# Graph attention, layer 2: another placing of the second head's values and of one pass's block end

### What does this kernel compute?

```python
h = relu(layernorm(x))                              # (4096, 128)
W1h, W2h, W3h = (h @ W.T + b).reshape(n, 2, 64)     # for W1, W2, W3
s1 = einsum('nhc,hc->nh', W1h, a1)
s2 = einsum('nhc,hc->nh', W2h, a2)
e = leaky_relu(s1[:, None, :] + s2[None, :, :], 0.2)
e = where(adj[:, :, None] == 1, e, NEG)
att = softmax(e, axis=1)
x = x + einsum('ijh,jhc->ihc', att, W3h).reshape(n, 128)
```

### What does the change do?

The eight products of the second head start at units 13, 15, 17, ... 27 instead of 8, 11, 14, ... 29, each with its high half three units and its low half four units later, as before. Pass 1 (the second pass) had a placing of its own for the block end of pass 0: ScalarE's copies in its unit 1 after two sign pieces, VectorE's two sums right after unit 0. It now takes the placing of all later passes: the copies in unit 2 after one sign piece, the first sum inside unit 1, the second behind it, and the other five steps later.

```diff
-STEPS_AT = ((1, 1.5, 2, 2.5, 3, 4, 4.5, 5, 5.5, 6.5, 7, 7), (0, 0, 0.5, 1, 1.5, 2.5, 4), (0.5, 1, 1.5, 2, 2.5, 3.5, 5))
+STEPS_AT = ((1, 1.5, 2, 2.5, 3, 4, 4.5, 5, 5.5, 6.5, 7, 7), (0.5, 1, 1.5, 2, 2.5, 3.5, 5))
...
-OTHER_HEAD = tuple(range(8, 32, 3))
+OTHER_HEAD = tuple(range(13, 29, 2))
...
-SUMS_AT = (2, 1, 2)
-SIGN_LEAD = (1, 2, 1)
+SUMS_AT = (2, 2)
+SIGN_LEAD = (1, 1)
...
         def scalar_unit1(act, p, g):
-            form = 1 if p == 1 else 2
-            if g == SUMS_AT[form] and p > 0:
-                lead = SIGN_LEAD[form]
+            if g == SUMS_AT[1] and p > 0:
+                lead = SIGN_LEAD[1]
...
             def pass1(p):
 
-                at, earlier = STEPS_AT[1 if p == 1 else 2], (block_of(p - 1), head_of(p - 1))
+                at, earlier = STEPS_AT[1], (block_of(p - 1), head_of(p - 1))
```

### What did one profiled run look like?

The page is one execution under the profiler, slowest core; times in us unless marked ns, Lnnn a source line. Parts: engine busy times, 40 slices in busy tenths (PEclk is TensorE's granted clock), DMA queues, the critical chain, the costliest instruction groups (busy, mean ns, idle before and its releaser), DMA issues. The chain is left out here.

```text
span 559.3 us, 16160 instructions
## 1 busy us (share of the span) xinstructions
PE 521.2 (93%) x6482; PEld 477.8 (85%) x6482; DVE 494.5 (88%) x903; ACT 434.9 (78%) x617; POOL 22.8 (4%) x28
## 2 busy tenths in 40 slices
PE   5769999999999999999964999999999999999994
PEld 4448888888888888888853998999999999999994
DVE  4799999999999999999569999999999979799883
ACT  0769996777868695956268999999898979799850
POOL 1300001010101010101010000000000000000000
PEclk9889999999999999999995999999999999999998
DMA  8998599999999999995414653544555365636010
GB/s 277 302 358 269 173 330 405 356 356 352 392 343 386 324 407 352 398 338 215 152 40 124 218 190 115 187 155 120 185 152 180 134 200 150 227 116 190 3 40 21
DMA packets 73423, 129.09 MB, mean 231 GB/s; under 512 B 6616, under 2 KB 14488, under 8 KB 73368
## 3 DMA queue, kind: packets, MB, share of 16 engines
q1 hardware_dynamic: 68632, 125.95, 64.8%
q10 hardware_dynamic: 4736, 2.36, 1.6%
HBM read 109.38 MB, written 18.91 MB: 229 GB/s over the span
## 5 line engine op out<-in xcount | busy, mean ns | idle before, releaser
L431 PE MATMUL banks<-xy,mask 128*128 128x130 f16 x4096 | 245.5, 220 | 1.6 <-DVE mask L412 1.6
L431 PEld LDWEIGHTS banks<-xy,mask 128*128 128x128 fp8e4 x4096 | 242.6, 98 | 2.1 <-DVE mask L412 1.5
L460 PE MATMUL banks<-xy,mask 128*128 128x258 f16 x2048 | 232.2, 274 | 4.9 <-DVE mask L368 4.3
L460 PEld LDWEIGHTS banks<-xy,mask 128*128 128x128 fp8e4 x2048 | 200.0, 98 | 36.2 <-issue 5.5
L300 ACT ACTIVATE sign<-edge,nfc 128x1024 int8<-128x1024 f32 x201 | 211.8, 1136 | 0.0
L267 ACT ACTIVATE sign<-f1bc,nfc 128x512 int8 (+1 forms) x256 | 160.6, 718 | 0.0
L350 DVE TENSOR_SCALAR edge<-raw 128x2048 uint8<-128x2048 int32 x64 | 78.0, 1221 | 0.2 <-issue 0.2
L489 ACT ACTIVATE tb<-banks,uvcur 128x258 f32<-128x258 f32 x32 | 15.1, 472 | 57.8 <-PE banks L460 57.8
L360 DVE SCALAR_TENSOR_TENSOR mask<-edge,sign 128x512 int32<-128x512 int32 x64 | 43.6, 681 | 1.9 <-ACT sign L267 0.8
L368 DVE SCALAR_TENSOR_TENSOR mask<-edge,mask 128x512 int32<-128x512 int32 x64 | 43.8, 684 | 0.1
L397 DVE TENSOR_SCALAR sign<-edge,nfc 128x1024 int8<-128x1024 f32 x55 | 40.8, 743 | 0.0
(11 more groups left out here) (140 smaller groups left out, 277.5 us busy)
## 6 DMA issues: line engine op xcount, KB each, us to landing
raw<-in_adjT SPq DMA_DIRECT2D x64, 1024.0 KB, 7.4
codes<-edge SPq DMA_DIRECT2D x64, 256.0 KB, 7.4
f1bc<-codes SPq DMA_DIRECT2D x32, 512.0 KB, 3.6
featT<-codes SPq DMA_DIRECT2D x32, 512.0 KB, 3.6
edge<-f_rows SPq DMA_DIRECT2D x8, 512.0 KB, 4.8
x<-in_x ACTq DMA_DIRECT2D x4, 512.0 KB, 11.2
featT<-in_inlayer2T SPq DMA_DIRECT2D x4, 512.0 KB, 8.1
result<-x SPq DMA_DIRECT2D x3, 512.0 KB, 5.1
```

Of the source, the lines that this page charges most:

```text
L431: mm = nc.tensor.matmul(bank[k][:, 130 * kind:130 * kind + 130], mask1(g, kind)[:, c], v[:, G * g + j, hh, kind, :, :], start=False, stop= ...
L460: mm = nc.tensor.matmul(sums(L, k, 0)[kind], mask_of(L, g, kind, 0)[:, c], v[:, t, 0, kind, :, :], start=begin, stop=end)
```

### How fast was the old version?

| what | before |
|---|---|
| median of 3 runs | 562.8 us (562.7 to 563.23) |
| the profiled execution, its own time | 561.06 us |
| the profiled execution, span | 559.3 us |
| granted TensorE clock, mean | 0.975 |
| TensorE matmul busy | 521.2 us (93%) |
| VectorE busy | 494.5 us (88%) |
| ScalarE busy | 434.9 us (78%) |
| matmuls of layer 2 (L431), 4096 | 245.5 us busy |

### What was expected?

The prediction took TensorE to set the end in layer 2. It added 0.4 us at the first boundary and 0.9 at the third, 1.3 us rounded down for slack, giving 564.0 us, range 562.2 to 565.2.

### Did it help?

Change in run time: +0.26%.

The changed kernel takes 563.3 us (median of 18 runs, 562.03 to 565.65) against 562.52 us for the kernel before in the same measurement (18 runs). The ratio is 1.0026, 95% interval 1.0015 to 1.0037: slower by 0.8 to 2.1 us. The ratio is not that of the two medians, which are 0.8 us apart; the means of the same runs are 1.3 us apart. In the profiled executions the span went from 559.3 to 560.7 us.

What follows compares the result with a forecast made beforehand.

Steps and rivals of the forecast that it cites:

- VectorE's bill of 31.7 us each for passes 2 and 3, with four products and four low halves: VectorE, passes 2 and 3: 4.9 us of products and low halves, 22.6 masks, 4.2 block end; 31.7 us a pass.
- the start-to-start prices of the prediction: VectorE, unit with a sign piece: 1.14 + 0.66 + about 1.14, some 2.9 us; each further step about 0.6.
- TensorE's 30.8 us a pass: Passes 2 and 3: TensorE needs 30.8 us a pass, against 31.7 us for VectorE.
- VectorE's lead shrinks from some 3 us at unit 17 to about 1 at unit 24: Units 17 to 24: denser products and low halves cut VectorE's lead over TensorE from some 3 us to about 1.
- The third boundary costs 0.6 us for the first sum and 0.3 for the second, 0.9 together: Start of pass 3: first sum behind unit 25's first mask, so TensorE waits about 0.6 + 0.3 us.
- By the next boundary the products have ended and the lead is back: Boundary after pass 3: products over, VectorE's lead restored; no further cost was added to the sum.
- The first boundary: pass 1 starts 1.6 us later, unit 9 0.4 us later: After pass 0: later copies and sums delay pass 1 about 1.6 us; 1.31 us gap vanishes; unit 9 +0.4 us.
- The rival: the missing early products give VectorE enough lead for both boundaries: Units 8 to 12 without products: both boundaries free, 1.31 us gap gone, 561.6 us; no chance of its own stated.
- The total: Whole kernel: 0.4 + 0.9 = 1.3 us slower, rounded down for slack; 564.0 us predicted.

### Why was the prediction right, and where its mechanism was not?

**The cause.** The changed kernel is slower because VectorE has more work in pass 2 than TensorE takes for a pass. From its second sum in pass 2 to that in pass 3 VectorE took 31.60 us (369.98 to 401.58 us), with four products and four low halves in it and no wait; TensorE needs about 30.5 us for a pass. Before the change the same stretch of VectorE took 30.52 us (369.63 to 400.15 us), with three of each. The two ends of the stretch in VectorE's timelines, first of the kernel before, then of the changed one:

```profile
369.63 0.70 DVE L518 TENSOR_TENSOR acc<-banks,tb 128x520 f32<-128x520 f32 x1
...
400.15 0.69 DVE L518 TENSOR_TENSOR acc<-banks,tb 128x520 f32<-128x520 f32 x1
```

```profile
369.98 0.69 DVE L517 TENSOR_TENSOR acc<-banks,tb 128x520 f32<-128x520 f32 x1
...
401.58 0.69 DVE L517 TENSOR_TENSOR acc<-banks,tb 128x520 f32<-128x520 f32 x1
```

The difference ends as waiting of TensorE: pass 2 took 31.53 us instead of 30.57. With the products in every third unit but everything else as changed, pass 2 took 30.51 us and the kernel's median was 561.44 us against 562.65 us for the changed kernel beside it. The smaller part, 0.29 us, arises at the first pass boundary, where ScalarE's copies and VectorE's sums come later, the sums behind masks. With that later block end alone the kernel lost 0.38 us over seven passes of layer 2, and with the moved products alone 0.43 us; together they lose 1.32, mostly because each alone removes or shortens the same wait of 1.31 us at unit 9, and it can be removed only once.

The chain of waits of the changed kernel from 370 to 404 us shows it without a calculation: it runs through VectorE's instructions, one behind the other, and only 4.0% of it is matmuls of L430, where in the kernel before, in the same window, 96% of it is TensorE's matmuls. (35.7% of the changed kernel's chain is "issue", time between those instructions in which no wait shows.) A part of it (start, us, what):

```profile
386.66 0.68 DVE x L557
387.34 0.61 DVE raw L792
387.95 0.61 DVE xy L800
388.56 1.14 DVE mask L407
389.70 0.07 DVE sign L396
```

*VectorE's bill of 31.7 us each for passes 2 and 3, with four products and four low halves.* For pass 2 the total was right, 31.60 measured, with two small misses that cancel: masks and sign pieces took 22.90 us instead of 22.6, and the block end 3.82 instead of 4.2. For pass 3 it was wrong: from unit 24 on only two products are left beside four low halves, and VectorE took 30.51 us (401.58 to 432.09 us). One unit in the changed kernel, from VectorE's timeline, bears out the start-to-start prices of the prediction, 1.14, 0.66 and 1.14 us for the masks and the sign piece and about 0.6 for each further step:

```profile
387.26 0.69 DVE L792 TENSOR_TENSOR raw<-vals,E 128x520 f32<-128x520 f32 x1
387.87 0.69 DVE L800 SCALAR_TENSOR_TENSOR xy<-xy,raw 128x520 f16<-128x520 f16 x1
388.48 1.22 DVE L407 SCALAR_TENSOR_TENSOR mask<-featT,sign 128x1024 int32<-128x1024 int32 x1
389.62 0.75 DVE L396 TENSOR_SCALAR sign<-edge,nfc 128x1024 int8<-128x1024 f32 x1
390.28 1.22 DVE L411 SCALAR_TENSOR_TENSOR mask<-featT,mask 128x1024 int32<-128x1024 int32 x1
```

*TensorE's 30.8 us a pass.* A little high: the prediction's own 26.6 us for seven units gives 30.4 for eight, and before the change pass 3 took 30.52 and pass 2 30.57. VectorE's surplus in pass 2 is therefore 1.1 us and not 0.9.

*VectorE's lead shrinks from some 3 us at unit 17 to about 1 at unit 24.* Right. The second mask of unit 17 ended 2.8 us before TensorE could start that unit and that of unit 24 ended 1.1 us before; in the kernel before it was 2.9 and 2.7 us.

*The third boundary costs 0.6 us for the first sum and 0.3 for the second, 0.9 together.* The total was near, its two terms were not: pass 2 became 0.96 us longer, with a wait of 0.81 us at the first sum, and the second sum cost 0.05 us (from the first bank group of pass 3 to the fifth 2.31 us instead of 2.26). That they add up to nearly the forecast is luck. The step that failed is the place given for the loss, that the first sum stands behind unit 25's first mask. With that sum moved ahead of the mask the wait near 400 us went, pass 2 fell to 30.56 us, and pass 3 rose to 31.55 us through late masks; nothing was gained. The boundary was where VectorE's lead ran out, not what used it up.

*By the next boundary the products have ended and the lead is back.* Pass 3 did cost nothing more (30.57 us, as before within 0.05), but the lead was not back. At that boundary VectorE took the first sum without a wait, where in the kernel before it had waited 1.27 us for ScalarE's copy. The changed kernel's VectorE, then that of the kernel before:

```profile
429.68 0.70 DVE L517 TENSOR_TENSOR acc<-banks,tb 128x520 f32<-128x520 f32 x1
```

```profile
428.26 0.70 DVE L518 TENSOR_TENSOR acc<-banks,tb 128x520 f32<-128x520 f32 x1 [1.27 <-ACT tb L507]
```

Pass 3 cost nothing because VectorE's 30.51 us there just match TensorE's pass. The lead came back one boundary later, with a wait of VectorE of 3.55 us at 460.20 us.

*The first boundary: pass 1 starts 1.6 us later, unit 9 0.4 us later.* Right in size. The start of pass 1 moved from 336.17 to 337.90 us, which is 1.61 us counted from layer 2's start, the wait of 1.31 us at unit 9 vanished, and unit 9 started near 342.3 us, 0.4 us later; passes 0 and 1 together are 0.29 us longer. But the prediction put the delay down to ScalarE's late copies, and they are the smaller part. In the changed kernel the first sum, behind unit 9's first mask, waited only 0.31 us for the copy; by that, about 1.3 of the 1.61 us would be left to VectorE's order if the copy came in time (an estimate from this trace). And copies made early did not help: with the copies put back early and the sums left late, pass 0 took 35.12 us instead of 33.98, since the sum waits for unit 9's mask, the mask for a sign piece, and the sign piece then stood behind the copy. That kernel measured 1.0051 (1.0030 to 1.0071) of the time before.

*The rival: the missing early products give VectorE enough lead for both boundaries.* They did give it a lead at the second boundary, where VectorE waited 2.5 us for ScalarE's copy (its timeline, changed kernel):

```profile
367.57 0.70 DVE L517 TENSOR_TENSOR acc<-banks,tb 128x520 f32<-128x520 f32 x1 [2.50 <-ACT tb L506]
```

That wait is the end of the lead: VectorE cannot take the first sum before TensorE has finished the banks, so what it is ahead by then is lost. At unit 17 its lead was 2.8 us, against 2.9 in the kernel before, so the heavy stretch started from the same place. This is why work moved out of passes 0 and 1 did not pay for work moved into pass 2.

The total: 1.3 us expected from the terms, 1.32 us in the traces of layer 2, and 1.5 us by the ratio (0.0026 of 562.5 us; 0.8 to 2.1). The prediction said 564.0 us, and the median was 563.3 us; the kernel before stood at 562.52 rather than 562.8 us in that measurement, and the two medians differ by 0.8 us where 1.2 was forecast.

The Trainium skill bears on two points. "PSUM — Partial Sum Buffer", section "🎯 Summary: rules for kernel authors", has it that reads of PSUM beside running matmuls go to a different bank, each bank guarded by a semaphore. The trace agrees: all eight banks are in use, each sum frees four of them, and the first matmul of pass 1 starts 0.14 us behind the end of the first sum, the fifth bank group 0.06 us behind the end of the second. "Perfetto Trace Analysis", section "Optimization Strategy", says that the most-contended engine can change from one regime of a kernel to another. The trace agrees: over the whole span VectorE is busy 88% and TensorE 93%, but in pass 2 of the changed kernel (368.48 to 400.01 us) VectorE is busy 31.50 us and TensorE 30.73, and it is VectorE that the chain runs through.

What stays open: the kernel with products in every third unit is 0.25 us above before in the trace but measured 0.9988 (0.9975 to 1.0001). The last section looks at one candidate, a late clock of TensorE; no run shows that it is the reason.

### What carries over to other kernels?

When secondary work is spread over a pipeline, add up the helper engine's start-to-start times for each stage and compare them with what the bounding engine needs for that stage: 31.6 us against 30.5 us cost 1.0 us here, although the average over the layer had not changed. A lead that the helper has won counts only up to the next point where it must wait for the bounding engine, such as the emptying of PSUM. And before a wait is blamed on the order of instructions at the place where it shows, move that order: if the loss turns up a pass later, as it did here, look at the amount of work.

### What did the runs show of the hardware?

How long TensorE stays at the lower of its two clock levels at the start of layer 2 differs from execution to execution. In all kernels it runs nearly nothing in the 4 us before and its granted clock is 0.50 there (1.2 of 2.4 GHz). Two stretches around layer 2's start (from:to, us, busy time of each engine with instructions, granted clock, DMA share, GB/s), first of the kernel before, then of the changed one:

```profile
304.00:308.00 4.00, 4.00 (x52) 4.00 (x50) 4.00 (x6) 3.79 (x5) 0.00 (x0) 0.69 1.01 362
308.00:312.00 4.00, 4.00 (x72) 4.00 (x70) 4.00 (x6) 3.60 (x5) 0.00 (x0) 1.00 1.05 393
```

```profile
304.00:308.00 4.00, 4.00 (x39) 4.00 (x39) 4.00 (x6) 3.79 (x5) 0.00 (x0) 0.50 0.98 364
308.00:312.00 4.00, 4.00 (x56) 4.00 (x55) 4.00 (x5) 3.60 (x5) 0.00 (x0) 0.76 1.05 391
```

The eight bank groups of unit 0 start 0.97 us apart at the lower level and 0.52 us apart at the higher one, so the last of them started 4.90 us after the first in the kernel before and 6.42 us in the changed kernel, with 5.40 us in the latter's repeat. In the changed kernel this did not matter: the fifth bank group of pass 1 started 36.30 us after layer 2's start in both executions, because VectorE set that moment. In the kernel before, unit 9's masks stand behind the second sum, which waits for a copy that waited for TensorE (0.17 us at 336.22), so a late clock might reach its end. It did not in the one execution that bears on it: the kernel with only the products moved has the same block end, its last bank group started 5.64 us after the first, 0.74 us later than in the kernel before, and yet pass 0 took 32.37 us and the fifth bank group of pass 1 started 34.47 us after layer 2's start in both. Whether a clock as late as 6.4 us would lengthen the kernel before is not shown. The Trainium skill's "TensorE: Matmul & The Clock Gate", section "🔬 Part 1: The HAM clock gate (the "warmup" mystery)", says that the number of matmuls at the cold clock is run-variable, which these traces agree with.
